# Counts ahead of gates, bases by pieces, edge words joined in memory, and part of a scatter moved to a later stage

### What is the reference?

```python
edge_index = jnp.stack([src, dst])
x = _layernorm(x + _L0(x, src, dst, W, b))            # below
x = _layernorm(x + _L1(x, edge_index, edge_attr_40, edge_weight, node_type_119, node_vec, ...))
x = _layernorm(x + _L2(x, edge_weight1, ..., src, dst, edge_type_8))
x = _layernorm(x + _L3(x, edge_index, ...))

def _L0(features, src, dst, W, b):
    ci = rsqrt(maximum(segment_sum(ones, src), 1));  in_deg = segment_sum(ones, dst)
    cj = rsqrt(maximum(in_deg, 1))
    agg = segment_sum(features[src] * ci[src][:, None], dst) * cj[:, None]
    h = where(in_deg[:, None] > 0, agg, features)
    return relu(h @ W.T + b)

def _L1(h, edge_index, edge_attr, distances, atom_z, node_mult, ...):
    src, dst = edge_index
    gate = silu(edge_attr @ W1.T + b1) @ W2.T + b2 + sum(emb[atom_z[src]] * (emb[atom_z[dst]] @ adaptW.T))
    cw = where(distances < 6, 0.5 * (cos(pi * distances / 6) + 1), 0);  mj = node_mult[dst]
    agg = segment_sum(gate * h[dst] * (cw * mj)[:, None], src) / segment_sum(mj, src)[:, None]
    return layernorm(h + agg) * gamma + beta
```

### Which lines change?

Counts of round 0 go ahead of all gates, and ten gates follow them before the search (eight before the counts and six after, until now); eight come before the second search in place of three. The bases are split by four unequal pieces of tiles in place of all at once, the next piece after the rows of the piece before. Gates are stored in rows of 52 words, with 48 of them filled; the four other words of each edge are stored into the gap by a DMA, so a block is loaded back whole, where a ScalarE copy joined them until now. The last 8 blocks (63 tiles) of the second scatter are done in `nodes0`, and the load of `rows2` follows them there. In `nodes0` GpSimd's copy of x goes away and its product with `alone` goes to VectorE. The table has five buffers, into which x is loaded with a stride of 49 words.

```diff
-QUARTERS = ragged(NT, 13 * STEP)
+PIECES = [(0, 48), (48, 104), (152, 120), (272, NT - 272)]
+LATE = 8
+KEPT = (NU - LATE) * STEP
...
-        first, second, every = 8, 6, 3
-        third = first + second + U // every
-        fourth = third + 3
+        first, every = 10, 3
+        third = first + U // every
+        fourth = third + 8
+        soon = units[:U - LATE]
...
-                sp.dma_start(d["gate"].rearrange("(p t) c -> p (t c)", p=P)[:, t0 * D:(t0 + n) * D],
-                             gate[k % 2][:, 0:n * D]).then_inc(gate_stored[k % 2], 16)
+                sp.dma_start(d["gate"].rearrange("(p t) c -> p t c", p=P)[:, t0:t0 + n, 0:D],
+                             gate[k % 2][:, 0:n * D].rearrange("p (t c) -> p t c", c=D)).then_inc(gate_stored[k % 2], 16)
...
+            def store_extra(k):
+                t0, n = soon[k]
+                sp.wait_ge(z_picked, t0 + n)
+                    sp.dma_start(d["gate"].rearrange("(p t) c -> p t c", p=P)[:, t0:t0 + n, D:WS],
+                                 extra[:, t0:t0 + n, :]).then_inc(extra_stored[k % 2], 16)
+            def load_slot(k):
+                sp.wait_ge(extra_stored[k % 2], 16 * (k // 2 + 1))
+                if k >= SLOTS:
+                    sp.wait_ge(*landed(placed, k - SLOTS))
+                sp.dma_start(load[k % SLOTS][:, 0:n, :].rearrange("p t c -> p (t c)"), ...)
...
-            for k, (t0, n) in enumerate(units):
+            hold(pool, row_ready, 2 * len(PIECES), pool_passed)
+            for k, (t0, n) in enumerate(soon):
...
+            def spread_bases(r, q):
+                t0, n = PIECES[q]
+                cols = slice(t0, t0 + n)
+                st.did(v.tensor_copy(ab[:, cols, 0:LO].rearrange("h t l -> h l t"), run[:, :, cols]))
+                st.wait()
+                v.tensor_tensor(ab[:, cols, LO:2 * LO].rearrange("h t l -> h l t"), run[:, :, cols],
+                                ab[:, cols, 0:LO].rearrange("h t l -> h l t"), ALU.subtract).then_inc(ab_ready, 1)
...
+                        if q + 1 < len(PIECES):
+                            spread_bases(r, q + 1)
...
+            counts(0)
+            sum_up(0)
             for k in range(first):
                 gates(k)
-            counts(0)
-            sum_up(0)
-            for k in range(first, first + second):
-                gates(k)
-            search(0, first + second)
+            search(0, first)
...
-            def fill(k):
-                act.wait_ge(z_picked, t0 + n)
-                if k >= SLOTS:
-                    act.wait_ge(*landed(placed, k - SLOTS))
-                a(load[k % SLOTS][:, 0:n, D:WS], extra[:, t0:t0 + n, :], ACT.Copy).then_inc(slot_filled, 1)
+            def fetch(g):
+                wait(act, x_stored[g % DEEP], 16 * (g // DEEP))
+                    act.dma_start(rows[g % DEEP][:, :, 0:D], d["x"][0:NODES].rearrange("(p w) c -> p w c", p=P)[
+                        :, g * GN:(g + 1) * GN, :]).then_inc(x_loaded[g % DEEP], 16)
...
 def nodes0(nc, c, d, acc, rows2):
-                sp.dma_start(rows2[:, :, :], d["sorted2"].rearrange("(p t) c -> p t c", p=P)[:, :, D:WS]).then_inc(
-                    rows_loaded, 16)
+            own_rows(0)
+            late_unit(0)
+            own_rows(1)
+            for u in range(1, LATE):
+                late_unit(u)
...
+            for u in range(LATE - 3, LATE):
+                sp.wait_ge(*landed(u))
+                sp.dma_start(rows2[:, :, :], d["sorted2"].rearrange("(p t) c -> p t c", p=P)[:, :, D:WS]).then_inc(
+                    rows_loaded, 16)
...
-                nc.gpsimd.tensor_copy(kept[b][R, :, :], x[b][R, :, :]).then_inc(kept_ready, 1)
-                nc.gpsimd.tensor_tensor(own[R, :, :], x[b][R, :, :], spread(alone[R, :], D),
-                                        ALU.mult).then_inc(owned, 1)
+            for u, n in enumerate(tiles):
+                for i in range(n):
+                    nc.gpsimd.indirect_dma_start(
+                        out=d["sorted2"], in_=late[:, u, i, :], in_offset=None,
+                        out_offset=bass.IndirectOffsetOnAxis(ap=late_row[:, u * STEP + i:u * STEP + i + 1], axis=0),
+                    ).then_inc(placed[u % 3], 16)
...
+                v.tensor_tensor(own[R, :, :], x[b][R, :, :], spread(alone[R, :], D), ALU.mult).then_inc(owned, 1)
```

More of the change, by code:

```diff
@@ L387, with piece_of @@
 CBANK = 32
-QUARTERS = ragged(NT, 13 * STEP)
+PIECES = [(0, 48), (48, 104), (152, 120), (272, NT - 272)]
 FOUR = 4
-def quarter_of(t):
-    return t // (13 * STEP)
+LATE = 8
+KEPT = (NU - LATE) * STEP
+def piece_of(t):
+    return sum(t >= t0 for t0, _ in PIECES) - 1
 def sort_edges(nc, c, d):
@@ L437, in sort_edges @@
         junkw = run_home[:, 0:FOUR * NW].rearrange("p (i w) -> p i w", i=FOUR)
[L438 to L442, removed]
+        junk = half[:, 8 * FOUR * P + 4 * STEP * D:8 * FOUR * P + 4 * STEP * D + STEP * P].rearrange("p (i e) -> p i e", i=STEP)
+        DEEP = 5
+        rows = [hot_home[:, b * GN * (D + 1):(b + 1) * GN * (D + 1)].rearrange("p (t c) -> p t c", c=D + 1)
+                for b in range(DEEP)]
+        assert DEEP * GN * (D + 1) <= NT * (HI + LO) // 2 and SLOTS * STEP * WS <= LO * (NT + 1)
         ps = PSUM_OF[nc]
@@ L445, in sort_edges @@
             s.sem(n) for n in ("dst_loaded", "src_loaded", "pay_loaded", "z_loaded", "dist_loaded", "ones_placed"))
-        x_loaded, x_stored = s.sems("x_loaded", 2), s.sems("x_stored", 2)
+        x_loaded, x_stored = s.sems("x_loaded", DEEP), s.sems("x_stored", DEEP)
         stepped, hot_ready, counted, c_copied, summed_up, tot_ready = (
@@ L461, in sort_edges @@
                                                                           "gate_copied"))
-        slot_loaded, slot_filled = s.sems("slot_loaded", SLOTS), s.sem("slot_filled")
+        slot_loaded, extra_stored = s.sems("slot_loaded", SLOTS), s.sems("extra_stored", 2)
+        late_stored = s.sem("late_stored")
         placed = s.sems("placed", 3)
@@ L468, in sort_edges @@
         half_at = [sum(len(halves[i]) for i in range(k)) for k in range(U + 1)]
-        first, second, every = 8, 6, 3
-        third = first + second + U // every
-        fourth = third + 3
+        first, every = 10, 3
+        third = first + U // every
+        fourth = third + 8
+        soon = units[:U - LATE]
+        assert fourth + U // every == U + 1
         def landed(sems, k):
@@ L505, in _ @@
                 sp.wait_ge(gate_stored[b], 16 * len(range(b, U, 2)))
-            for k, (t0, n) in enumerate(units):
+            sp.wait_ge(cut_ready, 1)
+            sp.wait_ge(row_ready, 2 * len(PIECES))
+            sp.dma_start(d["row2"].rearrange("(p t) -> p t", p=P)[:, KEPT:NT], row[1][:, KEPT:NT].bitcast(F32)).then_inc(
+                late_stored, 16)
+            def store_extra(k):
+                t0, n = soon[k]
+                sp.wait_ge(z_picked, t0 + n)
+                with nc.allow_non_contiguous_dma(reason="four words of each row of gate"):
+                    sp.dma_start(d["gate"].rearrange("(p t) c -> p t c", p=P)[:, t0:t0 + n, D:WS],
+                                 extra[:, t0:t0 + n, :]).then_inc(extra_stored[k % 2], 16)
+            def load_slot(k):
+                t0, n = soon[k]
+                sp.wait_ge(extra_stored[k % 2], 16 * (k // 2 + 1))
                 if k >= SLOTS:
                     sp.wait_ge(*landed(placed, k - SLOTS))
-                sp.dma_start(load[k % SLOTS][:, 0:n, 0:D],
-                             d["gate"].rearrange("(p t) c -> p t c", p=P)[:, t0:t0 + n, :]).then_inc(
+                sp.dma_start(load[k % SLOTS][:, 0:n, :].rearrange("p t c -> p (t c)"),
+                             d["gate"].rearrange("(p t) c -> p (t c)", p=P)[:, t0 * WS:(t0 + n) * WS]).then_inc(
                     slot_loaded[k % SLOTS], 16)
+            store_extra(0)
+            for k in range(1, len(soon)):
+                store_extra(k)
+                load_slot(k - 1)
+            load_slot(len(soon) - 1)
+            sp.wait_ge(late_stored, 16)
             sp.wait_ge(starts_stored, 32)
@@ L522, in _ @@
             for k, (t0, n) in enumerate(units):
-                if t0 % (13 * STEP) == 0:
-                    hold(pool, row_ready, quarter_of(t0) + 1, pool_passed)
+                if any(t0 == a for a, _ in PIECES):
+                    hold(pool, row_ready, piece_of(t0) + 1, pool_passed)
                 if k >= 3:
@@ L531, in _ @@
                     ).then_inc(scattered[k % 3], 16)
-            for k, (t0, n) in enumerate(units):
-                if t0 % (13 * STEP) == 0:
-                    hold(pool, row_ready, len(QUARTERS) + quarter_of(t0) + 1, pool_passed)
+            hold(pool, row_ready, 2 * len(PIECES), pool_passed)
+            for k, (t0, n) in enumerate(soon):
                 if k >= 3:
@@ L537, in _ @@
                 hold(pool, slot_loaded[k % SLOTS], 16 * (k // SLOTS + 1), pool_passed)
-                hold(pool, slot_filled, k + 1, pool_passed)
```

(129 more changed lines are left out.)

4 lines of the change are left out of this document (1 added, 3 removed).

### Where does the old version spend its time?

How to read it: one execution, slowest core, us unless ns; L and a number is a source line. 1 busy time by engine, 2 the same in 40 slices (tenths; PEclk the granted TensorE clock), 3 DMA queues, 4 the chain that set the end, 5 groups by cost and what they waited for, 6 DMA issues and landing times. The chain is left out here.

```text
span 5252.2 us, 60202 instructions
## 1 busy us (share of the span) xinstructions
PE 2995.6 (57%) x17781; PEld 2495.0 (48%) x17781; DVE 3431.1 (65%) x8950; ACT 1056.4 (20%) x2375; POOL 2726.9 (52%) x2445
## 2 busy tenths in 40 slices
PE   3877805541566644355554428888886636666700
PEld 2555502220466644355554425666665636666700
DVE  4787807773444448677779977777777864443489
ACT  2332201110000012000015554444441100000211
POOL 0288777776877722677730017775000047776224
PEclk9999956675555555555555557877885555555555
DMA  1110101115111152122112221111001321111113
GB/s 42 35 33 25 33 3 41 41 41 177 16 19 19 19 52 94 41 39 40 39 29 54 49 40 20 20 20 15 1 1 49 113 67 19 19 19 40 48 37 110
DMA packets 288926, 212.80 MB, mean 41 GB/s; under 512 B 212862, under 2 KB 257696, under 8 KB 288624
## 3 DMA queue, kind: packets, MB, share of 16 engines
q1 hardware_dynamic: 144784, 90.48, 7.2%
q0 software_dynamic: 75072, 50.40, 6.1%
q10 hardware_dynamic: 68768, 68.25, 3.9%
HBM read 129.41 MB, written 79.43 MB: 40 GB/s over the span
## 5 line engine op out<-in xcount | busy, mean ns | idle before, releaser
L1072 POOL DMA_INDIRECT last_rows<-tmp_table,keep_take x391 | 426.9, 1092 | 746.3 <-SPq L1178 627.4
L1072 POOL DMA_INDIRECT l_rows<-tmp_table,keep_take x391 | 399.7, 1022 | 564.0 <-POOLq L172 445.2
L528 POOL DMA_INDIRECT tmp_sorted<-sort_pay,sort_row x391 | 439.8, 1125 | 293.2 <-DVE sort_row L629 174.3
L1072 POOL DMA_INDIRECT l_rows<-tmp_table,l_take x391 | 432.5, 1106 | 149.4 <-issue 118.9
L1072 POOL DMA_INDIRECT gcn_rows<-tmp_table,keep_take x391 | 428.0, 1095 | 134.1 <-issue 118.9
L540 POOL DMA_INDIRECT tmp_sorted<-sort_cnt,sort_row x391 | 392.5, 1004 | 119.1 <-issue 119.1
L1093 DVE TENSOR_TENSOR l_acc<-l_acc,psum 128x49 f32 (+2 forms) x1222 | 267.7, 219 | 237.0 <-PE psum L1150 87.5
L685 DVE SCALAR_TENSOR_TENSOR sort_run<-psum,sort_early 128x392 f32<-128x392 f32 x391 | 196.8, 557 | 230.7 <-PE psum L820 230.7
L1150 PE MATMUL psum<-last_rows,last_hot_main 128*128 128x48 f32 x782 | 176.9, 413 | 225.6 <-ACTq L1084 150.1
L820 PE MATMUL psum<-sort_zw,sort_pohT 128*128 128x392 bf16 x391 | 123.3, 459 | 315.1 <-ACT sort_pohT L896 314.8
L1796 PE MATMUL psum<-l_rows,n_hot 128*128 x784 | 173.7, 414 | 203.3 <-DVE n_hot L1807 203.3
(11 more groups left out here) (332 smaller groups left out, 9043.0 us busy)
## 6 DMA issues: line engine op xcount, KB each, us to landing
flt_gate<-tmp_sorted SPq DMA_DIRECT2D x48, 208.0 KB, 2.4
tmp_table<-n_row ACTq DMA_DIRECT2D x14, 700.0 KB, 3.3
n_x<-tmp_table SPq DMA_DIRECT2D x28, 350.0 KB, 3.2
tmp_table<-sort_hot ACTq DMA_DIRECT2D x14, 686.0 KB, 4.4
sort_hot<-in_x ACTq DMA_DIRECT2D x14, 672.0 KB, 6.8
n_x<-in_x SPq DMA_DIRECT2D x14, 672.0 KB, 4.6
tmp_table<-l_acc ACTq DMA_DIRECT2D x28, 336.0 KB, 5.1
n_x<-tmp_table SPq DMA_DIRECT2D x28, 336.0 KB, 3.0
```

Source lines behind the costliest of these rows:

```text
L528: nc.gpsimd.indirect_dma_start(out=d["sorted"], in_=pay[:, t, :], in_offset=None, out_offset=bass.IndirectOffsetOnAxis(ap=row[0][:, t:t + ...
L1072: self.nc.gpsimd.indirect_dma_start(out=self.msgs[:, j * self.S:(j + 1) * self.S], out_offset=None, in_=table, in_offset=bass.IndirectOffs ...
```

### How fast was the old version?

| what | before |
|---|---|
| median of 3 runs | 5260.48 us |
| profiled execution: its own time, its span | 5253.95 us, 5252.2 us |
| busy over the span: TensorE, VectorE, GpSimd, ScalarE | 57%, 65%, 52%, 20% |
| first three blocks of gates leave ScalarE at | 50.81, 57.88, 64.91 us |
| second subtraction of each round's bases starts at | 142.9 and 401.1 us |
| first read of x for table0 is issued, last store of table0 is issued | 1219.05, after 1278.89 us |
| DMA queue 1: packets, MB, share of 16 engines | 144784, 90.48, 7.2% |

### What was expected?

GpSimd bounds the sorting stage before the change, VectorE after: its end moves from near 1289 to 1245 us, 44 sooner, less 5 us lost in the node stage; 5215 us predicted, range 5160 to 5262.

### What happened to the run time?

New time over old: 0.9777, so faster.

The kernel after the change takes 5140.39 us (median of 4 runs, 5136.16 to 5143.81), the kernel before 5257.36 us in the same session: a ratio of 0.9777 with a 95% interval of 0.976 to 0.9794, about 117 us faster. The profiled executions differ by 110 us (span 5142.1 after 5252.2): the one before was 3.4 us under its median, the one after 3.4 us over.

The account below looks back on a forecast made before the run.

Parts of the forecast that it names:

- 98 steps of one-hots and picks: Sorting stage, VectorE: no longer held back by GpSimd, these steps need about 5 us each, ending at 1154.
- 664 for the end of the second round's ranks: Sorting stage: VectorE, with its pieces and eight more gates, ends its second ranks near 664 us.
- 85 for the table: Sorting stage's end: the table, with 48-word rows loaded in short packets, takes some 80 to 90 us more.
- its 1204: Sorting stage: 63 scatters at 1.31 us, 82 us, leave the second set, letting GpSimd end near 1204.
- the 5 us that the prediction took off for the node stage: Node stage: own rows loaded first, against 14 VectorE products, 63 scatters and the narrow load; counted as even, 5 us lost.
- the first scatter at 180 us: Sorting stage: search starts near 156 after ten gates at 7 us; first scatter near 180, 38 us sooner.
- the pieces of the bases: Sorting stage: the other pieces, some 36 us, hold the running scatters, so the first set still ends near 775.
- The strongest way to the other side: VectorE holds late scatters over 2 us each, node stage grows 60 us, search slows: 5285 us; slower overall given 0.14.

### Why was the prediction wrong: the right direction, less than half of the gain?

The main cause of the measured 117 us is that GpSimd, whose scatters set the end of the sorting stage, has 63 of them less there, while VectorE, which builds the table on the other path to that end, no longer waits for the scatters and is done before them. With the 63 scatters put back into the stage the kernel took 5230.33 us, 85 more than the kernel after (ratios 0.9939 and 0.9777 to the kernel before). With the late scatters kept but the words joined by ScalarE again, it took 5200.73 us, 55 more, because the table then ended last. Neither part gives its gain alone. With both undone it took 5228.54 us, from where the late scatters alone gain 28 us (5200.73) and the join in memory alone nothing (5230.33): the two together account for 84 us of the gain, and the other parts of the change, whose shares are not shown one by one, for the remaining 34.

- Failed: the prediction said that the 98 steps of one-hots and picks need about 5 us each, so that VectorE would be last, ending the stage at 1245 us. The steps took 3.7 us (367 us from the first pick at 698.7 to the last at 1065.8), the table's last store was issued at 1142.1, and GpSimd was last. About 5 us is what the durations of a step's instructions sum to: 474.1 us over 98 steps in the kernel before, 4.8 each. But those durations overlap. In the kernel after, the four groups of picks and one-hots sum to 469.0 us (196.0 + 148.2 + 94.7 + 30.1), and all but a few of their instructions lie in a stretch of 367 us in which VectorE is busy for 367.1. The kernel before already showed the true pace: its steps came every 3.8 us (655.48 to 659.32) until ScalarE's join began to wait for scatters. With 3.8 the prediction's own sum would have put VectorE's end near 1121 (664 for the end of the second round's ranks + 372 + 85 for the table), made GpSimd last, and at its 1204 given a gain of 85 us instead of 44. The 664 was too early as well, as these ranks ended at 683, but that changes nothing in who is last. The Trainium skill names such an overlap (Perfetto Trace Analysis, section "Optimizing Scalar/DVE Operations"): the profiled latency of an instruction is about twice the engine-busy time of its data access, since the half that waits for the write's acknowledgement overlaps with the next instruction. This trace agrees that the rows overlap, by 469 us against 367.
- Too small as well, by some 20 us: GpSimd's end, predicted near 1204; its last scatter started at 1183.6. The first set ended at 762 and not at 775, the second took 1.29 us per scatter and not 1.31. The rest of the difference is the 5 us by which the first gather follows sooner on the last scatter, the 5 us that the prediction took off for the node stage, and the 7 us by which the medians differ more than the profiled executions.
- Right: the first scatter at 180 us (179.5). It is right by two errors that cancel: the ten gates that stand before the search took 75 us (81.69 to 156.64) and not 70, as all but the first two came at 8.6 us and not 7 (92.80 to 153.04 in seven steps), but TensorE was free for them at 81.7 and not at 86, which is the predicted start of the search, 156, less 70.
- Right: the pieces of the bases hold the scatters and take back most of the earlier start. Of 39.0 us, 23.8 were lost in a longer first set. The size was too large: the passes' full 36 us were charged, but the six scatters that lie under them last 36.4 us together and would have taken 6 without them, and the rest of the set became some 7 us shorter, so that it ended at 762 and not at 775. With the bases of the first round split all at once before the search, where VectorE stood idle, the kernel took 5112.11 us, 34 less than the kernel after.
- Right: the node stage comes out even. It took 276 us before and 273.5 after; without any late scatters 273.4. The strongest way to the other side that was named, late scatters of over 2 us and a node stage longer by 60, did not come: the 63 ran from 1762.7 to 1854.3 us, 1.48 each, and were done 127 us before the narrow load was issued. That narrow load, of four words out of each row, now ends the stage (issued at 1981.14, the next stage's first load at 2016.11); the stage's last table store, issued at 1992.43, lands some 3 us later, so about 20 us of the 35 stand exposed. Before the change the load stood ahead of the first own rows, whose issue took 29 us behind it.

### What carries over to other kernels?

Time a stretch of short VectorE instructions by their starts, not by the sum of their durations: here the sum was 28% too long, and it put the wrong engine last. Where two engines' paths end a stage together, take work from the one and untie the other in the same step; either alone shows little. Here, from the kernel with both undone, moving the late scatters alone was worth 28 us and untying the join alone nothing, both together 84. An earlier start of an engine can be given back under work that holds it: see whether that work can be done in a hole ahead of the start.

### What did the runs show of the hardware that had not been expected?

Whether a pass of VectorE holds the scatters depends on the pass, and not on its length alone. In the kernel before, one scatter lasted 26.37 us, from 374.85, under a scan of 13.21 us and the cast behind it, and the next 27.27 us under a subtraction of 27.31 us; the scan and the subtraction have two inputs in SBUF. A reduction of 6.66 us just ahead of the scan, with one input, held none: the scatters beside it lasted 0.97 us each.

```profile
366.35 6.66 DVE L574 TENSOR_REDUCE sort_tot<-sort_cnt 25x16 f32<-25x6256 f32 x1 [2.72 <-ACT sort_cnt L852]
...
374.08 13.21 DVE L586 TENSOR_TENSOR_SCAN sort_run<-sort_mask,sort_cnt 25x6272 f32<-25x6272 bf16 x1
387.32 13.79 DVE L591 CAST sort_ab<-sort_run 25x6256 bf16<-25x6256 f32 x1
401.15 27.31 DVE L593 TENSOR_TENSOR sort_ab<-sort_run,sort_ab 25x6256 bf16<-25x6256 f32 x1
```

Transfers went slower beside DMAs with rows of 192 bytes, though no run changed these rows alone. With gates stored in such rows, the next attributes, loaded behind that store on the same queue, were used 3.6 to 4.3 us after their issue in place of 2.4 to 2.6 (such as 97.45 to 101.51 after, 58.76 to 61.20 before); that is most of the growth of a gate's pace from 7.0 to 8.6 us, and it stood ahead of the first scatter. Beside loads of x in such rows, the stores of the table, which are themselves as before, went from 4.4 to 10.8 us to landing, and their issue on ScalarE's queue from 0.33 to 4.96 us in the median; the number of table buffers changed with them. The slower table cost nothing in the kernel after, since GpSimd ended later.

```profile
L915 ACTq DMA_DIRECT2D tmp_table<-sort_hot x14: 332/333/380, 1226.3 to 1283.0; - x14
...
L929 ACTq DMA_DIRECT2D tmp_table<-sort_hot x14: 326/4961/6944, 1072.4 to 1142.1; - x14
```

The median of one scatter was 969 ns before and 958 to 962 ns in the kernel after and in the four kernels with parts undone, with no change to the scatter itself. Over the 782 scatters of the kernel before, such 10 ns would be 8 us on the path. No run tells the cause.
